# The first eight casts of the QKV weights no longer wait for the transposes of x

**Profile.** One profiled execution on the slowest core, in us unless ns is written; L12 is line 12 of the kernel. 1 busy time (PEld: TensorE's weight loads), 2 busy tenths in 40 slices (PEclk: granted clock), 3 DMA queues, 4 the chain that ended last, 5 costly groups with the idle time before them and its releaser, 6 DMA issues.

```text
span 2538.7 us, 21307 instructions; the slowest of 8 cores (2511.1 to 2538.7 us)
## 1 busy us (share of the span) xinstructions
PE 1738.5 (68%) x7298; PEld 728.0 (29%) x7298; DVE 847.9 (33%) x1010; ACT 580.8 (23%) x618; POOL 450.5 (18%) x428
## 2 busy tenths in 40 slices
PE   0222326787857776787877877788688778878586
PEld 0000102333323332332333333333233333333232
DVE  0022221444133433344144424433334424541211
ACT  0011101332123311332133212331133223221111
POOL 6511110122011110132021112211112202220000
PEclk9766667999979988999999988998899898999898
DMA  8999997331573249232753257314833373315333
GB/s 114 128 132 127 127 112 196 99 120 50 151 185 107 55 130 207 93 119 69 194 148 108 73 160 185 113 48 134 205 109 97 90 215 122 120 50 158 112 96 120
DMA packets 251788, 316.07 MB, mean 125 GB/s; under 512 B 91171, under 2 KB 173092, under 8 KB 249380
## 3 DMA queue, kind: packets, MB, share of 16 engines
q1 hardware_dynamic: 215332, 201.44, 29.5%
q0 software_dynamic: 16768, 77.61, 18.0%
q10 hardware_dynamic: 19584, 35.66, 4.7%
HBM read 318.80 MB, written 54.53 MB: 147 GB/s over the span
## 4 chain that ended last, share of the span: by engine, by line
PE 48%; DVE 17%; ACT 12%; DMA 7%; issue 6%; another core or an unknown queue 4%; POOL 3%; SPq 2%; ACTq 1%; DVEq 0%; POOLq 0%
PE D_ps L725 11%; PE C_ps L725 11%; DVE runs L529 9%; PE A_ps L453 9%; PE A_ps L782 4%; PE B_ps L782 3%; DMA wo_buf<-wo_s 3%; ACT sgb L735 3%; DVE denc L381 2%; ACT L735 2%; PE C_ps L598 2%; PE B_ps L598 2%; PE D_ps L598 2%; PE A_ps L598 2%
## 5 line engine op out<-in xcount | busy, mean ns | idle before, releaser
L725 PE MATMUL C_ps<-y1T,wg_buf 128*128 128x512 bf16 x1536 | 389.2, 412 | 149.8 <-ACT sgb L735 109.4
L453 PE MATMUL A_ps<-xT,wq_buf 128*128 128x512 bf16 x1024 | 268.0, 421 | 254.6 <-DMA wq_buf<-wq_s 170.9
L725 PE MATMUL D_ps<-y1T,wu_buf 128*128 128x512 bf16 x1536 | 347.1, 379 | 4.4 <-DVE hbuf L742 2.6
L551 POOL TENSOR_TENSOR runs<-qb,runs 128x1024 f32<-128x1024 f32 x64 | 148.7, 2345 | 853.7 <-DVE states_sb L538 853.7
L725 PEld LDWEIGHTS C_ps<-y1T,wg_buf 128*128 128x128 bf16 x1536 | 157.2, 105 | 379.6 <-issue 238.5
L742 DVE TENSOR_TENSOR hbuf<-D_ps,sgb 128x1024 bf16<-128x1024 f32 x96 | 117.6, 1225 | 417.3 <-ACT sgb L735 417.1
L453 PEld LDWEIGHTS A_ps<-xT,wq_buf 128*128 128x128 bf16 x1024 | 106.2, 106 | 413.2 <-issue 323.5
L375 PE MATMUL B_ps<-denr,bones_sb 128*128 128x512 bf16 x128 | 51.7, 497 | 238.5 <-POOL denr L363 149.5
L363 POOL TENSOR_TENSOR denr<-qb,runs 128x1024 bf16<-128x1024 f32 x64 | 150.2, 2347 | 312.6 <-PE B_ps L375 312.4
L725 PEld LDWEIGHTS D_ps<-y1T,wu_buf 128*128 128x128 bf16 x1536 | 149.2, 98 | 188.9 <-issue 10.9
L735 ACT ACTIVATE sgb<-C_ps,cv_sb 128x1024 bf16<-128x1024 f32 x96 | 107.0, 1114 | 408.1 <-PE D_ps L725 407.6
(11 more groups left out here) (80 smaller groups left out, 1588.0 us busy)
## 6 DMA issues: line engine op xcount, KB each, us to landing
wg_buf<-wg_s SPq DMA_DIRECT2D x192, 256.0 KB, 2.9
wu_buf<-wu_s SPq DMA_DIRECT2D x192, 256.0 KB, 4.1
wd_buf<-wd_s SPq DMA_DIRECT2D x384, 128.0 KB, 2.3
wo_buf<-wo_s SPq DMA_DIRECT2D x256, 128.0 KB, 3.2
wq_buf<-wq_s POOLq DMA_DIRECT2D x120, 256.0 KB, 3.3
wq_buf<-wq_s ACTq DMA_DIRECT2D x72, 256.0 KB, 4.8
out<-work ACTq DMA_DIRECT2D x64, 256.0 KB, 5.3
xbf<-x POOLq DMA_DIRECT2D x32, 256.0 KB, 163.4
```

The costliest lines, as they stand in the source:

```text
L453: t.matmul(o, a, b, start=f1, stop=f2),
L551: lambda v, q_=qv, r_=kvpart: v.tensor_tensor(r_.rearrange("p (o t) -> p o t", o=2), q_, r_.rearrange("p (o t) -> p o t", o=2), OP.mult),
L725: t.matmul(o, a, b, start=f1, stop=f2),
```

**Timings so far.**

- time, median of 2 runs: 2773.9 us (2766.09 to 2781.7)
- profiled execution's own time: 2540.29 us
- its span, slowest core (7): 2538.7 us
- spans of the 8 cores: 2511.1 to 2538.7 us
- mean granted TensorE clock, core 7: 0.885
- TensorE matmul busy: 1738.5 us, 68%
- VectorE, ScalarE, GpSimd busy: 847.9, 580.8, 450.5 us
- DMA queue of the casts (q0): 77.61 MB, 18.0% of the 16 engines' span
- first QKV matmul starts: 71.66 us

**Task.**

```
x  = layernorm(x + attn(x))                      # 16 x 2048 x 1024
x  = layernorm(x + ffn(x))
attn: q,k,v = split(x @ w_qkv);  q,k = elu(.)+1;  kv = k*v
      run(z)[t] = d*run(z)[t-1] + z[t]           # two decays d for each of 16 heads
      out_d = q*run(kv) / max(sum(q*run(k)), 1e-6)
      concat(out_fast, out_slow) @ w_out
ffn:  (silu(x @ wg.T) * (x @ wu.T)) @ wd.T       # hidden 3072, int weights / 127
```

**Change tried.** The four casts of `("wq", 0)` and the four of `("wq", 4)` have no wait any more; all the others wait for the transposes of the first subtile as before. In the order of the casts, `("wo", 8)` and `("wo", 12)` now come before `("wg", 0)` and `("wu", 0)`. Everything else is unchanged.

```diff
             ch = mkch(f"cc_{key}_{c0}")
+            gate = [] if (key == "wq" and c0 < 8) else [(ch_xt, 4 * 16)]
             for mi in range(c0, c1):
                 prog.op("gpsimd",
                         lambda g, d=dst[mi], z=src[mi]:
                             g.dma_start(out=d, in_=z),
-                        waits=[(ch_xt, 4 * 16)], inc=ch, inc_n=16)
+                        waits=gate, inc=ch, inc_n=16)
...
         order = [("wq", 0), ("wq", 4), ("wq", 8), ("wq", 12), ("x", 1),
                  ("wq", 16), ("wq", 20), ("wo", 0), ("wo", 4), ("x", 2),
-                 ("wg", 0), ("wu", 0), ("wo", 8), ("wo", 12),
+                 ("wo", 8), ("wo", 12), ("wg", 0), ("wu", 0),
                  ("wg", 4), ("wu", 4), ("x", 3), ("wg", 8), ("wu", 8),
```

**Predicted.** The prediction took the first pass of A to be bound by bytes moved through full DMA engines, with nothing changed after it. Its sum was 2773.9 - 8 = 2766 us, range 2738 to 2788 us.

**Outcome.** About level: a run takes 0.4% less time than it did.

| | before | changed |
|---|---|---|
| median of all runs | 2554.99 us (42 runs) | 2540.65 us (43 runs) |
| changed / before | | 0.996, 95% interval 0.9941 to 0.9979 |
| profiled execution, spans of cores 0 to 3 | 2517.2, 2521.9, 2528.6, 2517.5 us | 2515.9, 2528.3, 2526.3, 2515.9 us |
| spans of cores 4 to 7 | 2511.1, 2517.5, 2532.2, 2538.7 us | 2523.6, 2532.8, 2566.9, 2576.7 us |

The ratio is some 10 us (0.004 x 2550), by the interval 5 to 15 us. Core 7 of the changed kernel is read only up to 460 us, and core 0 is taken where the kernels are compared.

What follows compares the result with a forecast made beforehand.

Steps and rivals of the forecast that it cites:

- the first term of its sum: Whole kernel: the time of before, put in as 2773.9 us, from which the saving was taken.
- The whole first pass of A is paced by bytes moved, not by arithmetic.: First pass of A: DMA engines full from the first weight casts to about 380 us; TensorE waits 148.2 us for wq.
- after 360 us, when all of the casts have nearly drained: End of the first pass: wo, wg and wu are wanted only then, so reordering their casts moves nothing.
- I take 8 us: First 28 us: casts begin at about 16.6 us in place of 27.8, saving 8 us, at most 11.2 us of latency.
- 4 to 6 us of idle DMA time: Second and third slices of 10.5 us, at 6 and 8 tenths busy: idle time the earlier casts would win.
- The transposes will be slower beside the casts, but xT is needed only when the first wq chunk has landed, over 40 us later, so that is hidden.: Opening transposes of x: slowed by the casts, at no cost, as xT is wanted over 40 us later.
- a slip of the transposes by 25 us: Opening, strongest opposite case: transposes starve, the casts' queue runs dry some 15 us, giving 2789 us; no separate chance given.
- Taking wo 8 to 15 ahead of wg and wu 0 to 3 moves nothing.: Order of the weight casts: no effect, since these weights are wanted after 360 us, with the casts nearly drained.
- 2766 us.: Whole kernel: forecast time, 2773.9 - 8; within 2% given 0.92, faster or slower by over 2% 0.04 each.

**Why the direction and the size were right, and why the absolute time and three steps were wrong.**

The main cause of the measured outcome: letting eight casts past the wait for the transposes (the gate) brings the first QKV matmul forward by 18 us (70.3 to 51.9 us, means of 8 cores) and the start of the first part B, the multiplication by `w_out`, by 44 us (361.3 to 317.3 us). But the opening, the stretch up to the end of that part B, ended in every run only after the queue of casts had drained (its last packet), at 382.0 us before and 382.8 us after. Until then part B's loads of wo get a small share of full DMA engines (12 to 59 us each to land, 2 to 4 us once the casts had drained): part B takes 87.2 us in place of 45.6 us and ends 21.6 us after the drain in place of 24.9 us. So some 3 us of 44 are left in the opening, counted from the drain; in absolute time part B ended at 404.5 to 410.2 us in three executions with the new gate and at 406.9 and 410.1 us in two with the old one. With 16 of the 144 casts left out of both kernels, the earlier start does count: the gap of the mean spans widens from 7.1 us (give or take 3.5) to 21.8 us (give or take 3.6).

The step of the forecast that failed by far the most is the first term of its sum, the time of before: 2773.9 us was put in, and 2554.99 us was measured. The steps one by one:

- "The whole first pass of A is paced by bytes moved, not by arithmetic." Right of the opening as a whole, and it is why the time hardly moved: five profiled executions of kernels with the old and the new gate drained at 382 to 389 us, and a kernel that started every cast at once drained at 386.2 us too. Wrong of part A: with not a byte fewer in the queue it ended 44 us earlier. Of these, 18 us are the earlier first matmul, and 26 us a shorter part A (265.4 us in place of 291.0), since the first wq tiles were cast and loaded before the other casts started. On core 7, once the first matmul had run, TensorE next waited for wq until 94 us before and until 190 us changed. The forecast therefore had wo wanted "after 360 us, when all of the casts have nearly drained"; it was wanted at 317 us, 65 us ahead of the drain, and that wait it did not foresee.
- "I take 8 us", off the start of the casts. The measured ratio 0.996 is 10 us, 5 to 15 by its interval, so size and direction held. The reasons behind them did so only in part. The forecast took 4 to 6 us of idle DMA time from the slices between 10 and 31 us. In the records, the idle time from 15 to 60 us is 3.1 us on core 0 before the change and 3.2 us after it (as means of 8 cores, in stretches of 1 us with a share above 1 taken as 1, 4.2 and 3.9 us): the first casts filled one hole, and another opened between 31 and 52 us, while the other casts waited for the transposes. Next to no idle time was won, so that 8 us met the measured 10 is in part luck. What the trace has instead is the 3 us of part B after the drain.
- "The transposes will be slower beside the casts, but xT is needed only when the first wq chunk has landed, over 40 us later, so that is hidden." This step was wrong. With their eight casts ahead, the loads of wq landed early, and the transposes, which took up to 33.9 us to land on core 7 (10.5 us at most there before), became what the first matmul waited for, 42.4 us on core 7. It still started earlier, because the other casts stayed behind the transposes: for 9 to 13 us on each core the queue of casts moved nothing (4 to 5 us before), and the loads of wq and the rest of the transposes had the engines to themselves. TensorE's wait for wq fell from 148.2 to 55.4 us. The forecast had named a slip of the transposes by 25 us as what might make it slower, with a queue that runs dry for 15 us. The slip came (the other casts waited 33.6 us for the transposes in place of 11.2), but the loads of wq, which have to be moved anyhow, took the place of the casts.
- Why a transpose starves: the argument is that its pieces are small and each waits behind large ones. On core 0 the records show 4096 pieces of 256 bytes for the four transposes, 256 for each of the 16 engines, beside packets of the casts of 16 KB that take 2.3 us each (median). With every cast in flight, 126 of an engine's 256 pieces were still to come at 26 us, and until the last landed at 194.3 us an engine took some 67 packets of casts: an estimate of two pieces for each cast packet. With eight casts in flight there are only 8 such packets on an engine, and the slowest transpose was over after 30 us. The Trainium skill, DMA: Bandwidth & Descriptors, "Queues, rings and completion order", says that each engine goes round-robin between the rows that have work and changes only at packet boundaries. By that rule, a queue of big packets slows a queue of small ones by its packet time for each turn; the low count of pieces for each cast packet agrees with it, but the records don't name the engine of a packet, so the turns themselves are not shown.
- "Taking wo 8 to 15 ahead of wg and wu 0 to 3 moves nothing." With this order alone the first matmul (70.3 us) and the end of part B after the drain (24.3 us) stayed as before, and the time was 0.9982 (0.994 to 1.0024) of before. Nothing in the trace speaks for the order; the interval leaves room for some us either way.
- "2766 us." This missed by 225 us for a reason that has nothing to do with the change: the sum began at 2773.9 us, the median of the two runs then known, although the profiled execution had taken 2540.29 us. The median of all 42 runs of before is 2554.99 us, so this one term was 219 us too high. From that start the same 8 us give 2532 us, and from the median of all 42 runs 2547 us; 2540.65 us was measured. A gap of 9% between the timed runs and the profiled execution of one kernel was itself the sign that the range had to hold both.
- Still open: where the rest of the 10 us is. The opening accounts for 3 us, and only if the drain itself is not moved by the change: it came at 382.0 and 385.8 us with the old gate and at 382.8, 388.1 and 389.0 us with the new one, too few executions to tell. The mean span of the cores fell by 7.1 us (give or take 3.5); with the new gate and the old order it fell by 4.1 us (give or take 3.7), and with the new order and the old gate by 2.7 us (give or take 3.7), which is not told from nothing. A single profiled execution can't show the rest, since the drain alone moves by 7 us between executions, and the time from the end of part B to the end of the kernel by up to 10 us.

**What to carry to other kernels.**

When a background queue of casts or copies keeps the DMA engines full, a phase that needs those engines may end only when that queue is empty, as here; bringing forward the work beside it then only moves the wait, so look for the instant of the drain and for bytes that can leave the phase (here 16 casts of x that part A of subtile 4 reads over 800 us later). What shares the engines with such a queue should be let through first: holding most of the large casts back until the small transposes had landed cost nothing that the runs show, and letting them all go cost 2%. And where timed runs and the profile of one kernel disagree by far more than the change is worth, settle first which of them the forecast starts from.

**What the runs showed of the hardware that was not expected.**

- Four DMA transposes of 128 x 1024 bf16 landed in at most 9 to 14 us, by core, with no casts of weights beside them, in at most 26 to 47 us beside eight, and in up to 174 us beside the whole queue (172.6 us on core 0). There the engines reported a share of 0.98 to 1.00 while TensorE stood still from 60 to 180 us, so the share alone shows nothing of it; the time from issue to landing does.
- SyncE's queue itself was held by it: issuing one transpose took 79.5 us at most (1.3 us at least) in the kernel in which no cast waits. The loads of wo (128 x 512 bf16) starve beside the casts in the same way: 12.2 to 58.8 us to land on core 0 of the changed kernel before the drain, 2.1 to 3.7 us after it.
- The mean granted clock over cores and runs was 0.884 before and 0.878 to 0.879 in the two kernels with the gate opened for the first eight casts. The difference lies in the opening: by the profiles it was 0.708 before and 0.667 changed from 0 to 420 us (means of 8 cores), and 0.924 and 0.921 from there on. On core 0, part B in small pieces from 340 to 380 us ran at 0.50 where the stretch had 0.59 before.
